# Decoder layer on one core: tables and Wqkv loaded first, the other weights behind them, and the waits moved to the first readers

### Which function is being tuned?

```python
def _L0_attn_ref(x, Wqkv, Wout):              # h=16 heads of d=32, T=256
    q, k, v = jnp.split(x @ Wqkv, 3, axis=-1)
    ...                                       # to heads
    q, k = _apply_rope(q, k)
    scores = jnp.einsum('bhqd,bhkd->bhqk', q, k) / jnp.sqrt(jnp.float32(d))
    weights = jax.nn.softmax(jnp.where(allowed[None, None], scores, -jnp.inf), axis=-1)
    return jnp.einsum('bhqk,bhkd->bhqd', weights, v).transpose(0, 2, 1, 3).reshape(Bx, Tx, C) @ Wout

def _L0_xattn_ref(q, k, v, igate_kernel, igate_bias, fgate_kernel, fgate_bias, rms_scale):
    gate_in = jnp.concatenate((q, k, v), axis=-1)
    ig, fg = gate_in @ igate_kernel + igate_bias, gate_in @ fgate_kernel + fgate_bias
    ...                                       # mLSTM of 4 heads, then
    return h * jax.lax.rsqrt(var + 1e-06) * (1.0 + rms_scale)

def _L0_ffn_ref(x, Wq, bq, Wk, bk, Wv, bv, Wr, br, Wo, bo):
    dist = jax.nn.softmax(jnp.mean(x @ Wr + br, axis=1), axis=-1)   # 4 of 16 heads are picked
    ...                                       # attention with the picked heads of Wq, Wk, Wv
    return out @ Wo + bo

x = _layernorm(x + _L0_attn_ref(x, L0_attn_Wqkv, L0_attn_Wout), axis=-1)
x = _layernorm(x + _L0_xattn_ref(x, ctx_1024, ctx_1024, ...), axis=-1)
x = _layernorm(x + _L0_ffn_ref(x, ...), axis=-1)
```

### What was edited?

SyncE issues the tables and the mask first, then the first sequence, then the pieces of weights, and behind them the six other single rows and the twelve columns. One semaphore for the loads becomes two, one for the split pieces becomes two (Wqkv, and Wout with Wo), and the tables that VectorE prepares are parted: identity and mask ahead of the pieces, the other three at the head of step 1. The low parts of Wout and Wo are subtracted on GpSimd and no longer on VectorE. The waits that stood ahead of the pipeline go to the readers: TensorE waits for Wqkv in the first products, for the mask in the first scores, for Wout in the projection, and TensorE and ScalarE wait for the other loads and tables at the first turn of stage b, which is in step 1.

```diff
--- before.py
+++ after.py
@@ -212,9 +212,10 @@
     def count(name, per=1):
         return Count(nc, name, per)
 
-    setup_loaded, out_stored = count("setup_loaded"), count("out_stored", 16)
+    first_loaded, setup_loaded, out_stored = count("first_loaded"), count("setup_loaded"), count("out_stored", 16)
     staged = [count(f"staged{i}", 16) for i in range(6)]
-    stage_hi, stage_split, tables_ready, half_ready = count("stage_hi"), count("stage_split"), count("tables_ready"), count("half_ready")
+    stage_hi, wqkv_split, wout_wo_split = count("stage_hi"), count("wqkv_split"), count("wout_wo_split")
+    mask_ready, tables_ready, half_ready = count("mask_ready"), count("tables_ready"), count("half_ready")
     filled, act_emptied, dve_emptied = count("bank_filled"), count("bank_emptied_by_act"), count("bank_emptied_by_dve")
 
     x_loaded, ctx_loaded = [count(f"x_loaded{i}", 16) for i in range(2)], count("ctx_loaded", 32)
@@ -512,10 +513,12 @@
     pieces += [(col(wo), wo_s)]
     columns = [(wgate[:, :, j * HX:(j + 1) * HX], col(g[i * D:(i + 1) * D, :])) for i, wgate in enumerate((wgate_q, wgate_k, wgate_v)) for j, g in enumerate((igk, fgk))]
     columns += [(bias_col[half * DF:(half + 1) * DF, j, :], b.rearrange("(h d) -> d h", d=DF)) for j, b in enumerate((bq, bk, bv)) for half in range(2)]
-    singles = [(const, nc.inline_tensor(table, name="tables").ap()), (gate_bias[:, 0:HX], row(igb, HX)), (gate_bias[:, HX:], row(fgb, HX)),
-               (p_t[:, 0, 0:P], nc.inline_tensor(np.triu(np.full((P, P), MASKED, np.float32), 1), name="mask").ap()), (rms_w, row(rms, DX)), (wr_s, col(wr)), (br_s, br.unsqueeze(0)), (bo_s, row(bo, D))]
+    first = [(const, nc.inline_tensor(table, name="tables").ap()), (p_t[:, 0, 0:P], nc.inline_tensor(np.triu(np.full((P, P), MASKED, np.float32), 1), name="mask").ap())]
+    singles = [(gate_bias[:, 0:HX], row(igb, HX)), (gate_bias[:, HX:], row(fgb, HX)), (rms_w, row(rms, DX)), (wr_s, col(wr)), (br_s, br.unsqueeze(0)), (bo_s, row(bo, D))]
+    FIRST = 16 * len(first)
     SETUP = 16 * (len(columns) + len(singles))
-    PIECES, Q_PIECES = len(pieces), 2
+    QKV_PIECES, Q_PIECES = 6, 2
+    REST = len(pieces) - QKV_PIECES
 
 
     def sync(engine):
@@ -547,6 +550,7 @@
         def stage_c(b):
             for _ in range(7):
                 yield
+            sp.wait_ge(wout_wo_split.sem, REST)
             sp.wait_ge(*routed(b, 6))
             if b:
                 sp.wait_ge(*out_stored(b - 1))
@@ -558,17 +562,18 @@
             for _ in range(1 + 2 + 1 + 3 + 9 + 32 + 2 * TT + 2):
                 yield
 
+        for dst, src in first:
+            engine.dma_start(dst, src).then_inc(first_loaded.sem, 16)
         load_x(0)
+        for n, (src, dst) in enumerate(pieces):
+            if n >= len(stages):
+                sp.wait_ge(wqkv_split.sem, n + 1 - len(stages))
+            engine.dma_start(stages[n % len(stages)], src).then_inc(staged[n % len(stages)].sem, 16)
         for dst, src in singles:
             engine.dma_start(dst, src).then_inc(setup_loaded.sem, 16)
         with nc.allow_non_contiguous_dma(reason="a few short columns, once"):
             for dst, src in columns:
                 engine.dma_start(dst, src).then_inc(setup_loaded.sem, 16)
-        for n, (src, dst) in enumerate(pieces):
-            if n >= len(stages):
-                sp.wait_ge(stage_split.sem, n + 1 - len(stages))
-            engine.dma_start(stages[n % len(stages)], src).then_inc(staged[n % len(stages)].sem, 16)
-        sp.wait_ge(stage_split.sem, PIECES)
         for s in range(NB + 2):
             in_turns(s, "sync", {"a": stage_a, "b": stage_b, "c": stage_c})
         sp.wait_ge(*out_stored(NB - 1))
@@ -604,6 +609,7 @@
 
             def rotary(u):
                 o = bank[("qk", u), b]
+                pe.wait_ge(wqkv_split.sem, QKV_PIECES)
                 pe.wait_ge(*empty[("x", TT - 1), b])
                 pe.wait_ge(*freed[("qk", u), b])
                 for m in range(2):
@@ -629,11 +635,13 @@
                 yield
 
             def projected(t, first, last):
+                pe.wait_ge(wout_wo_split.sem, REST)
                 for k in range(first, last):
                     done = mm3(bank[("out", t), b], part(att_t, slice(None), k, slice(t * P, (t + 1) * P)), part(wout_s, slice(None), k), k == 0, k == KT - 1)
                 return done
 
             def scores(u):
+                pe.wait_ge(mask_ready.sem, 2)
                 pe.wait_ge(*roped(b, u + 1))
                 if b or u:
                     pe.wait_ge(*(exped(b, 2 * u) if u else exped(b - 1)))
@@ -713,6 +721,9 @@
             yield
 
         def stage_b(b):
+            pe.wait_ge(setup_loaded.sem, SETUP)
+            pe.wait_ge(half_ready.sem, 5)
+            pe.wait_ge(tables_ready.sem, 3)
             for t in range(TT):
                 o = bank[("ctx", t), b]
                 pe.wait_ge(*ctx_loaded(b))
@@ -916,10 +927,7 @@
             yield
             yield
 
-        pe.wait_ge(setup_loaded.sem, SETUP)
-        pe.wait_ge(half_ready.sem, 5)
-        pe.wait_ge(stage_split.sem, PIECES)
-        pe.wait_ge(tables_ready.sem, 5)
+        pe.wait_ge(first_loaded.sem, FIRST)
         for s in range(NB + 2):
             in_turns(s, "tensor", {"a": stage_a, "b": stage_b, "c": stage_c})
 
@@ -1013,6 +1021,9 @@
                 yield
 
         def stage_b(b):
+            act.wait_ge(setup_loaded.sem, SETUP)
+            act.wait_ge(tables_ready.sem, 3)
+            act.wait_ge(half_ready.sem, 5)
             for site, dst in (("ctx", ctx_t), ("x1", x1_t)):
                 for t in range(TT):
                     yield
@@ -1166,10 +1177,7 @@
                 nc.scalar.mul(dst[0], stages[n % len(stages)], Q_SCALE).then_inc(stage_hi.sem)
             else:
                 nc.scalar.copy(dst[0], stages[n % len(stages)]).then_inc(stage_hi.sem)
-        act.wait_ge(setup_loaded.sem, SETUP)
-        act.wait_ge(tables_ready.sem, 5)
-        act.wait_ge(half_ready.sem, 5)
-        act.wait_ge(stage_split.sem, PIECES)
+        act.wait_ge(first_loaded.sem, FIRST)
         for s in range(NB + 2):
             in_turns(s, "scalar", {"a": stage_a, "b": stage_b, "c": stage_c})
 
@@ -1288,6 +1296,14 @@
                 m = v.tensor_scalar(x1[:, t, :], y_a[b % 2][:, t, :], ln["a"][1][:, t, 0:1], ln["a"][2][:, t, 0:1], ALU.subtract, ALU.mult)
             m.then_inc(x1_made.sem)
             yield
+
+        def tables():
+            dve.wait_ge(setup_loaded.sem, SETUP)
+            v.tensor_copy(minus_pick, c["minus_pick"][0:LO_AT + HX]).then_inc(tables_ready.sem)
+            dve.wait_ge(half_ready.sem, 5)
+            v.tensor_tensor(wgate_k[:, :, 0:2 * HX], wgate_k[:, :, 0:2 * HX], wgate_v, ALU.add).then_inc(tables_ready.sem)
+            v.tensor_scalar(rms_w, rms_w, 1.0, None, ALU.add).then_inc(tables_ready.sem)
+            dve.wait_ge(tables_ready.sem, 3)
 
         def stage_b(b):
             for _ in range(2 * 2 * TT):
@@ -1517,21 +1533,20 @@
             v.scalar_tensor_tensor(shift[:, :, 0], mv[:, :, 0], -1.0, rs[:, :, 0], ALU.mult, ALU.mult).then_inc(ln_shift.sem)
             yield
 
-        for n, (src, dst) in enumerate(pieces):
+        dve.wait_ge(first_loaded.sem, FIRST)
+        v.tensor_copy(eye_bf, eye).then_inc(mask_ready.sem)
+        v.tensor_copy(mask_bf, p_t[:, 0, 0:P]).then_inc(mask_ready.sem)
+        for n, (src, dst) in enumerate(pieces[:QKV_PIECES]):
             dve.wait_ge(stage_hi.sem, n + 1)
             if n < Q_PIECES:
-                v.scalar_tensor_tensor(dst[1], stages[n % len(stages)], Q_SCALE, dst[0].bitcast(F32), ALU.mult, ALU.subtract).then_inc(stage_split.sem)
+                v.scalar_tensor_tensor(dst[1], stages[n], Q_SCALE, dst[0].bitcast(F32), ALU.mult, ALU.subtract).then_inc(wqkv_split.sem)
             else:
-                v.tensor_tensor(dst[1], stages[n % len(stages)], dst[0].bitcast(F32), ALU.subtract).then_inc(stage_split.sem)
-        dve.wait_ge(setup_loaded.sem, SETUP)
-        v.tensor_copy(eye_bf, eye).then_inc(tables_ready.sem)
-        v.tensor_copy(mask_bf, p_t[:, 0, 0:P]).then_inc(tables_ready.sem)
-        v.tensor_copy(minus_pick, c["minus_pick"][0:LO_AT + HX]).then_inc(tables_ready.sem)
-        v.tensor_tensor(wgate_k[:, :, 0:2 * HX], wgate_k[:, :, 0:2 * HX], wgate_v, ALU.add).then_inc(tables_ready.sem)
-        v.tensor_scalar(rms_w, rms_w, 1.0, None, ALU.add).then_inc(tables_ready.sem)
-        dve.wait_ge(tables_ready.sem, 5)
-        dve.wait_ge(stage_split.sem, PIECES)
+                v.tensor_tensor(dst[1], stages[n], dst[0].bitcast(F32), ALU.subtract).then_inc(wqkv_split.sem)
+        dve.wait_ge(mask_ready.sem, 2)
+        dve.wait_ge(wqkv_split.sem, QKV_PIECES)
         for s in range(NB + 2):
+            if s == 1:
+                tables()
             in_turns(s, "vector", {"a": stage_a, "b": stage_b, "c": stage_c})
 
 
@@ -1661,15 +1676,19 @@
             yield
             yield
 
-        pool.wait_ge(setup_loaded.sem, SETUP)
```

(7 more changed lines are left out.)

### Where does the old version spend its time?

How to read it: one execution, slowest core, us unless ns; L and a number is a source line. 1 busy time by engine, 2 the same in 40 slices (tenths; PEclk the granted TensorE clock), 3 DMA queues, 4 the chain that set the end, 5 groups by cost and what they waited for, 6 DMA issues and landing times.

```text
span 2595.5 us, 52697 instructions
## 1 busy us (share of the span) xinstructions
PE 2319.3 (89%) x19200; PEld 1861.6 (72%) x19200; DVE 1915.3 (74%) x4590; ACT 1425.7 (55%) x4586; POOL 702.2 (27%) x1065
## 2 busy tenths in 40 slices
PE   3879999999999999999999999999999999999964
PEld 3657777777777777777777777777777777777753
DVE  3568777777777777877777777777787877777753
ACT  3445655565655556565556565555656555656532
POOL 0123232222233222223222223322222332222321
PEclk9999999999999999999999999999999999999976
DMA  4010111111111111011111111111101111111111
GB/s 111 17 33 26 42 42 50 50 42 31 44 34 50 50 50 42 26 42 42 50 50 42 33 42 34 50 50 50 42 26 42 42 50 50 43 34 32 34 33 41
DMA packets 267461, 109.70 MB, mean 42 GB/s; under 512 B 215234, under 2 KB 248258, under 8 KB 267202
## 3 DMA queue, kind: packets, MB, share of 16 engines
q1 hardware_dynamic: 258498, 89.54, 14.0%
q10 hardware_dynamic: 8704, 16.78, 1.7%
HBM read 89.51 MB, written 16.78 MB: 41 GB/s over the span
## 4 chain that ended last, share of the span: by engine, by line
PE 50%; DVE 29%; issue 9%; ACT 7%; POOL 3%; SPq 1%; DMA 1%; POOLq 0%; DVEq 0%; ACTq 0%
PE ps_g L581 37%; PE ps_g L589 8%; PE ps_s L581 5%; ACT p_a L931 4%; DVE neg_max L1219 3%; DVE decay L1339 2%; DVE qk L1212 2%; DVE ctx_t L1370 2%; DVE x_tok L1275 2%; POOL qk_rot L1557 2%; DVE ctx_t L1368 2%; DVE ln_stat_b L1182 1%; DVE ln_stat_a L1182 1%; DVE f_max L1450 1%; DVE r_dist L1407 1%
## 5 line engine op out<-in xcount | busy, mean ns | idle before, releaser
L931 ACT ACTIVATE p_a<-ps_s,neg_max 128x128 f32<-128x128 f32 (+1 forms) x1024 | 414.6, 438 | 64.0 <-DVE neg_max L1219 64.0
L581 PE MATMUL ps_g<-x_t_hi,wqkv_hi 128*128 128x256 f32 x1024 | 305.5, 298 | 22.9 <-DVE p_t L1248 21.5
L581 PE MATMUL ps_g<-x_t_lo,wqkv_hi 128*128 128x256 f32 x1024 | 287.3, 281 | 0.0
L581 PE MATMUL ps_g<-x_t_hi,wqkv_lo 128*128 128x256 f32 x1024 | 287.1, 280 | 0.0
L1219 DVE TENSOR_REDUCE neg_max<-ps_s 128x2 f32<-128x256 f32 (+1 forms) x512 | 258.7, 546 | 7.9 <-PE ps_s L581 7.9
L1644 POOL TENSOR_SCALAR p_all<-p_all,f_rec,g_bc 128x256 f32<-128x256 f32 x256 | 152.3, 607 | 367.5 <-DVE f_rec L1458 367.5
L1557 POOL TENSOR_TENSOR qk_rot<-qk_rot,const 128x512 f32<-128x512 f32 x128 | 164.4, 1284 | 298.3 <-DVE qk_rot L1205 298.3
L982 ACT COPY p_t<-ps_g 128x384 f32<-128x384 f32 x256 | 122.0, 478 | 199.8 <-PE ps_g L589 195.5
L931 ACT ACTIVATION_READ_ACCUMULATOR p_a<-ps_s,neg_max 128x1 f32 x1024 | 230.3, 225 | 0.0
L581 PEld LDWEIGHTS ps_g<-x_t_hi,wqkv_hi 128*128 128x128 f32 x1024 | 195.7, 191 | 40.0 <-DVE p_t L1248 27.6
L589 PE MATMUL ps_g<-const,p_a 128*128 128x128 f32 x1536 | 216.4, 278 | 5.5 <-DVE att_s L1265 2.3
(11 more groups left out here) (203 smaller groups left out, 6299.5 us busy)
## 6 DMA issues: line engine op xcount, KB each, us to landing
x_tok<-in_x SPq DMA_DIRECT2D x32, 512.0 KB, 3.7
ctx<-in_ctx SPq DMA_DIRECT2D x64, 256.0 KB, 3.4
p_all<-in_L_ffn_Wq SPq DMA_DIRECT2D x128, 128.0 KB, 2.7
pt_all<-in_L_ffn_Wk SPq DMA_DIRECT2D x128, 128.0 KB, 3.0
y_out<-in_L_ffn_Wv SPq DMA_DIRECT2D x128, 128.0 KB, 3.2
out<-y_out ACTq DMA_DIRECT2D x32, 512.0 KB, 2.8
x<-in_L_attn_Wqkv SPq DMA_DIRECT2D x2, 512.0 KB, 7.8
p_all<-in_L_attn_Wqkv SPq DMA_DIRECT2D x1, 512.0 KB, 4.3
```

Source lines behind the costliest of these rows:

```text
L581: return nc.tensor.matmul(o, l, r, start=first, stop=last)
L931: return nc.scalar.activation(o, i, f, **kw)
```

### How long did it take before?

| what | value |
|---|---|
| time, median of 3 runs | 2596.67 us (2593.72 to 2596.82) |
| time of the profiled execution | 2597.26 us |
| its span | 2595.5 us |
| TensorE matmul busy | 2319.3 us, 89% of the span |
| VectorE busy | 1915.3 us, 74% |
| ScalarE busy | 1425.7 us, 55% |
| GpSimd busy | 702.2 us, 27% |
| granted TensorE clock, mean of the span | 0.98 |
| chain that ended last, by engine | PE 50%, DVE 29%, issue 9%, ACT 7%, POOL 3%, SPq 1%, DMA 1% |
| loads | const 390.5 KB, mask 64 KB, a sequence 512 KB, a piece of weights 512 KB |

### What happened to the run time?

The edit hardly moved the run time (-0.32%).

The change makes the kernel a little faster: 2586.8 us median (2585.15 to 2590.06) against 2596.46 us before (2590.37 to 2598.47), 9.7 us less. The ratio of the runs is 0.9968, with a 95% interval from 0.9958 to 0.9977. The profiled execution took 2588.35 us, its span is 2586.6 us.

A forecast was written before the change was run, and what follows sets the result against it. The prediction took the setup's chain of issues, transfers and ScalarE copies to hold everything behind it; 16.1 us gained there less 3.9 us lost in step 1 gave -12.2 us, so 2584 us, range 2579 to 2590 us.

The forecast's parts named there:

- sign: Whole kernel: faster with chance 0.94, within 0.2% 0.04, slower 0.02.
- the setup: Ahead of the pipeline: ScalarE free for the first sequence near 19.5 us instead of 35.64, a gain of 16.1 us.
- the arrival of the first weights: In the setup: 966 KB ahead take about 2.5 us, so the first Wqkv piece arrives near 7.6 us.
- The loss in step 1: First turn of stage b: TensorE and ScalarE wait for VectorE's last three tables, about 3.9 us lost.
- The moment at which the context was let go: Step 1: first context tile held until some 98.6 us on the old scale, against transposed at 94.65 us before.
- the chain behind it: Step 1: products follow the context transposes by 4.97 us as before; turns end near 103.5 instead of 99.62 us.
- The sum: Whole kernel: -16.1 + 3.9 = -12.2 us, so 2584 us.
- The expected slower case: Whole kernel: mean granted clock 0.97 instead of 0.98 adds some 24 us to TensorE's matmuls, time about 2608 us.
- GpSimd's three subtractions: Low parts of Wout and Wo on GpSimd: should be done well before their readers, as should the late columns.

### Why was the prediction right in its sign and mechanism, and where its sizes missed?

**What it said of the setup.** The prediction held that everything ahead of the pipeline waits for a chain of issues, transfers and ScalarE copies, and that a microsecond less there is one less at the end. It put the first copy of the sequence at 19.5 us instead of 35.64, a gain of 16.1 us. It was at 20.71 us; the first products with Wqkv began at 22.86 instead of 37.78 us, 14.92 us sooner, and the write of x1 was 15.40 us sooner. The extra 0.48 us in step 0 was not traced to a cause. (It counted twenty loads ahead of the first piece of weights in the kernel before; there were twenty-one, and nothing hangs on it.)

**Where the gain comes from.** It is the two parts together. With the old load order and all else of the change kept, the first products came 3.4 us sooner than before; with the load order alone, all waits left ahead of the pipeline, 3.7 us; with both, 14.9 us. One queue issues the weights and the short columns, so whichever is issued last ends last, and every engine waited at the door of the pipeline for all of it. In the kernel before the weights were last, and ScalarE was done with them at 32.35 us. Weights first without moving the waits put the columns last: these held VectorE until 29.24 us while ScalarE had been done with the weights since 20.16 us. The prediction reckoned with both parts as one path, which was right, but it did not say that neither part alone would be worth more than a quarter of it.

**The term that was too large: the arrival of the first weights.** The prediction let 966 KB ahead of the first piece pass at the later pace of 1.35 us for 512 KB, and so expected the piece near 7.6 us. It came at 8.99 us. In the changed kernel the transfers were slower from 2 to 6 us than in the middle of the setup, as its table by stretches shows (window, length, busy us of each engine with counts, granted clock, DMA share, GB/s):

```profile
2.00:3.00 1.00, 0.00 (x0) 0.00 (x0) 0.00 (x0) 0.09 (x1) 0.00 (x0) 1.00 0.87 252
3.00:4.00 1.00, 0.00 (x0) 0.00 (x0) 0.00 (x0) 0.00 (x0) 0.00 (x0) 1.00 0.80 238
4.00:5.00 1.00, 0.00 (x0) 0.00 (x0) 0.63 (x2) 0.00 (x0) 0.76 (x5) 1.00 1.08 270
5.00:6.00 1.00, 0.00 (x0) 0.00 (x0) 0.00 (x0) 0.00 (x0) 0.55 (x1) 1.00 0.88 248
...
10.00:14.00 4.00, 0.00 (x0) 0.00 (x0) 3.68 (x3) 3.10 (x4) 0.00 (x0) 1.00 1.05 390
```

From 2 to 6 us the queue moved 238 to 270 GB/s, from 10 to 14 us 390. This is not the start of the launch as such: in the kernel before, which issues the sequence first and no weights behind the tables yet, the queue moved 364 and 392 GB/s from 3 to 5 us:

```profile
3.00:4.00 1.00, 0.00 (x0) 0.00 (x0) 0.00 (x0) 0.00 (x0) 0.00 (x0) 1.00 0.99 364
4.00:5.00 1.00, 0.00 (x0) 0.00 (x0) 0.00 (x0) 0.00 (x0) 0.00 (x0) 1.00 1.00 392
```

What in the new order slows the first megabyte was not parted, and it varies: with the same order of these loads ScalarE took the first piece at 8.35 us with the load order alone changed and at 8.74 us with stage b's waits moved. The eight pieces behind the first then took 10.77 us, as before (10.79). So the setup term missed by the price of its first megabyte, some 1.4 us of start, of which the faster step 0 gave a part back.

**The loss in step 1: foreseen, its cause shown, its size too small.** The prediction said that VectorE's last three tables, now behind the write of x1, would hold TensorE at the first turn of stage b, and that 3.9 us would be lost. 5.11 us were lost: the products of step 1 began 7.66 us after the start of the write of x1, where they had begun 2.55 us after it. That the wait is the cause, and that it sets the end, is shown: with TensorE's and ScalarE's waits moved behind the transposes of x1, to the gate products, and VectorE's operations left in place, the products began 2.91 us after that write and the kernel took 2582.37 us, 4.4 us less. The moment at which the context was let go was forecast to the tenth: 98.6 us on the old scale, and 83.19 + 15.40 = 98.59 us measured; a hit that close is in part luck, as the prediction allowed some 0.5 us for the three operations alone, and they ended 0.30 us behind the write, with 0.22 us more before the first transpose. What was too short was the chain behind it. The prediction took over the 4.97 us from the context transposes to the products; they took 6.14 us (83.19 to 89.33). The four transposes of a tile took 1.09 and 1.11 us, where the same ones had taken 0.63 and 0.65: the granted clock was 0.50 (1.2 of 2.4 GHz) in place of 1.00. With the transposes of the new sequence behind them, 1.12 us in place of 0.93, that is 1.11 us of the 1.17. By stretches, the kernel before from the context transposes to the write of x1 and from there to the products, then the kernel after from those transposes to the products, then the kernel with the waits moved from the write of x1 to the products:

```profile
94.60:97.20 2.60, 1.28 (x8) 0.84 (x8) 1.44 (x5) 1.38 (x3) 0.95 (x2) 1.00 0.02 6
97.20:99.60 2.40, 1.71 (x8) 1.25 (x8) 2.17 (x4) 0.61 (x2) 0.00 (x0) 0.57 0.16 31
```

```profile
83.00:89.30 6.30, 4.17 (x16) 3.00 (x16) 1.39 (x2) 2.23 (x4) 0.00 (x0) 0.50 0.28 83
```

```profile
79.90:82.70 2.80, 1.86 (x9) 1.49 (x9) 2.53 (x7) 0.63 (x2) 0.00 (x0) 0.50 0.26 36
```

The last three numbers are the granted clock, the DMA share and GB/s. The clock falls in step 1 of each of these kernels, near the start of the write of x1: at about 97.5 us before, 81.8 us with the change and 79.9 us with the waits moved. The idle 4.38 us are not needed for that: in the kernel before and with the waits moved, TensorE was at work on the context transposes, and its pauses ahead of the fall were 0.44 and 0.68 us. What the wait did is to put the context transposes behind the fall, where they had stood ahead of it. The lower level also lasted about twice as long, to 95.4 us with the change, where it had ended at 104.4 us before. The Trainium skill says in "TensorE: Matmul & The Clock Gate", Part 1, that the gate knows two rates and falls to half after TensorE has been idle; the trace agrees on the two rates, 1.00 and 0.50, but idle time alone does not tell here when the clock falls, as it fell behind pauses of 0.44 and 0.68 us as well, and the rows decide. So the wait was paid twice, once as the wait and once as the slower work behind it: 1.17 us of the 5.11 are the second.

**The sum.** The forecast was 16.1 - 3.9 = 12.2 us, the measured gain is 9.7. Of the 2.5 us between them 0.7 lie in setup and step 0 (16.1 against 15.40), 1.2 in step 1 (5.11 against 3.9), and 0.6 behind it (10.29 us ahead at the products of step 1, 9.7 in the medians). These go the same way, so the range of 2579 to 2590 us held by its width and not by errors that cancel. The last part is not one loss. In the profiled executions the lead was 11.00 us at the load of sequence 3 (173.04 and 162.04 us), so some 0.7 us came back inside step 1, and 9.90 us at the load of sequence 31. Two steps took more of it than others: from the load of sequence 15 to the next, and of 26 to the next, the changed kernel took 77.04 and 77.02 us, where the one before took 76.63 and 76.64. The two other kernels with the moved waits have the same two longer steps (76.97 to 77.03 us), the load order alone has not (76.73 and 76.70), so they come with the moved waits and what else changed beside the order; why was not traced. The expected slower case, a lower mean granted clock over the whole span, did not happen: 0.979 after, 0.980 before.

**The rest of the change.** GpSimd's three subtractions of Wout and Wo ended by 25.22 us (22.85 + 2.37), far ahead of the first projection with Wout at 71.4 us, and the last column was issued by 27.50 us, far ahead of the tables made from them at 82.59 us: neither was on the path, as was predicted. The first scores read the mask at 31.91 us, and VectorE had copied it at 4.32 us.

### What carries over to other kernels?

A load order and the waits on it are one decision: bringing some loads forward gains little while the engines still wait at their door for the ones that come last (here 3.4 us for the waits and 3.7 us for the order alone, 14.9 us together). Putting a wait "at the first reader" means the first instruction that reads the data: at the head of the stage that holds the reader it also stopped the context transposes, which read none of it, and cost a third of the lead. When a wait moves, look up the granted clock of the stretch into which the work behind it will fall, and price that work with it, not with the durations that the old trace shows.

### What did the runs show of the hardware that was not expected?

In the changed kernel the queue moved 238 to 270 GB/s from 2 to 6 us and 390 GB/s from 10 to 14 us; in the kernel before it moved 364 and 392 GB/s already from 3 to 5 us, and with the old order of the loads put into the change 392 and 371. So the slow start came with the new order of the loads and not with the start of the launch. The twelve short columns, 4 or 8 KB each, occupied SyncE's issue from 17.23 to 27.50 us in the changed kernel, and from 5.04 to 16.15 us before: about 10 to 11 us in either place, while the tables, the mask, the first sequence and the single rows took SyncE 0.36 to 0.51 us each to issue.

The recorded clock does not fit the pace of the first products. In the changed kernel it reads 1.00 from 22.8 to 27.0 us, but the first products (128x256) start 0.21 us apart there, as they do at a recorded 0.50 in step 1 (from 89.71 us), and 0.12 us apart from 27.34 us on.
